# One kernel of sliding-window attention and a LoRA-expert layer: halo tables on ScalarE, another order of matmuls, loads, adds and routers

### What does this kernel compute?

```python
# attention: 32 heads of 64, windows of 512, keys of the own and the previous block
scores = q @ k^T * 64**-0.5 + bias(dist)          # difference of Gaussians by distance
scores = where((dist >= 0) & (dist < 512), scores, -1e30)
m = maximum(scores.max(-1), sink)
p = exp(scores - m); denom = p.sum(-1) + exp(sink - m)
attn = (p @ v / denom) @ Wo
x = layernorm(x + attn)
# feed-forward: dense plus 8 experts of rank 16, top 2
probs = softmax(x @ router_w^T); w = top-2 of probs, normalised
ffn = x @ weight^T + sum_e w[e] * (x @ A[e]^T) @ B[e]^T * 2
x = layernorm(x + ffn)
```

### Which lines change?

The halo tables are made by ScalarE activations instead of GpSimd, and those of the next pair in two parts, one in each block of window 1. The first unit of a block is begun at the end of the block before: whole behind the scores if a product with V stands there, and with three of its 16 matmuls (1,536 columns) ahead of the scores if not. The shares of the second unit that run ahead of the transposes change. The residual rows of tile 2 (`load_r(2)`) are issued ahead of Wo's second and third parts instead of behind them, and all three a block earlier. The adds of Wo's partial products are put at a block's end, behind the PSUM copies, and every second copy of the last pair goes to ScalarE. The second head of window 1 of pair 0 is transposed by DMA too. The routers' transposes and low-rank matmuls are spread.

```diff
@@ halo_table
-            if flagged:
-                tok = put("G", lambda g, dst=dst, src=src: g.tensor_scalar(
-                    dst, src, flg, None, ALU.add), after=after + [bias_tok[pr, hh], t_fl],
-                    mark=True)
-            else:
-                tok = put("G", lambda g, dst=dst, src=src: g.tensor_copy(dst, src),
-                          after=after + [bias_tok[pr, hh]], mark=True)
+            fn = ACT.Identity if flagged else ACT.Copy
+            bias = flg if flagged else 0.0
+            tok = put("S", lambda e, dst=dst, src=src, fn=fn, bias=bias: e.activation(
+                dst, src, fn, bias=bias), after=after + [bias_tok[pr, hh], t_fl], mark=True)
@@ by_dma
-        return hh == 1 and 0 < steps[u][0] < 15
+        return hh == 1 and 4 <= u < 120
@@ unload
-        tok = put("V", lambda v: v.tensor_copy(dst, src), after=after, mark=True)
+        if pr == 15 and c % 2:
+            tok = put("S", lambda s: s.activation(dst, src, ACT.Copy), after=after, mark=True)
+        else:
+            tok = put("V", lambda v: v.tensor_copy(dst, src), after=after, mark=True)
@@ wo_group
-        add_chunk(t, oc, k, bank, tok, 0, i1 == NI)
+        if held_adds is not None:
+            held_adds.append((t, oc, k, bank, tok, 0, i1 == NI))
+        else:
+            add_chunk(t, oc, k, bank, tok, 0, i1 == NI)
@@ the loop over blocks
-        if n == 0 and c == 0 and pr + 1 < NPAIR:
-            load_bias(pr + 1, x_tok[2][3] if pr == 0 else None)
+        if u == 0:
+            load_bias(1, x_tok[2][3])
-            if pr == 15:
-                load_r(2, "G", [wv_done[7]])
-        feed.begin(0)
         feed.run()
         feed.begin(3)
+        if n == 0 and c == 0:
+            next_tables(pr)
+        if n == 1 and pr + 1 < NPAIR:
+            new_tables(pr + 1, c // 2)
         turns = [(w, hh) for w in (u, u + 1) for hh in range(2) if not by_dma(w, hh)]
-        share = {2: (0.3, 0.35), 4: (0.2, 0.25, 0.25, 0.2)}[len(turns)]
+        share = {2: (0.36, 0.38), 4: (0.25, 0.2, 0.25, 0.2)}[len(turns)]
-        if n == 0 and c == 0:
-            next_tables(pr)
-            if pr == 15:
-                load_wo(1, [wk_done[15], wv_done[7]])
-                load_wo(2, [wq_done[15], wv_done[7]])
-        if n == 1 and c == 0 and pr + 1 < NPAIR:
-            new_tables(pr + 1)
+        with_pv = bool(pending_pv) and m >= pending_pv[0][0]
...
         feed.run()
-        pv_due(m)
+        if n == 1 and c == 2 and pr + 2 < NPAIR:
+            load_bias(pr + 2)
+        if pr == 14 and n == 1 and c == 2:
+            load_r(2, "G", [wv_done[7]])
+            load_wo(1, [wk_done[15], wv_done[7]])
+            load_wo(2, [wq_done[15], wv_done[7]])
+        for add in held_adds:
+            add_chunk(*add)
+        held_adds.clear()
+        if with_pv:
+            pv_due(m)
+            feed.begin(0)
+        else:
+            feed.begin(0)
+            feed.run(1536)
+    held_adds = None
@@ routers
-    held = []
-    for t in range(4):
-        held.append((t, 0) + ffn_main(t, 0))
-        scx_transpose(t)
-    for h in held:
+    held = [(t, 0) + ffn_main(t, 0) for t in range(2)]
+    scx_transpose(0)
+    held += [(t, 0) + ffn_main(t, 0) for t in range(2, 4)]
+    scx_transpose(1)
+    for h in held[:2]:
         ffn_low(*h)
+    held.append((0, 1) + ffn_main(0, 1))
+    scx_transpose(2)
+    ffn_low(*held[2])
+    held.append((1, 1) + ffn_main(1, 1))
+    scx_transpose(3)
+    for h in held[3:]:
+        ffn_low(*h)
...
```

More of the change, by code:

```diff
@@ L335, in halo_table, with new_tables @@
             dst = f(TB[c % 2][hh] + 2 * c0, [1, c1 - c0])
-            if flagged:
-                tok = put("G", lambda g, dst=dst, src=src: g.tensor_scalar(
-                    dst, src, flg, None, ALU.add), after=after + [bias_tok[pr, hh], t_fl],
-                    mark=True)
-            else:
-                tok = put("G", lambda g, dst=dst, src=src: g.tensor_copy(dst, src),
-                          after=after + [bias_tok[pr, hh]], mark=True)
-            halo_tok[pr, hh, c] = tok
[L345 to L349, removed]
+            fn = ACT.Identity if flagged else ACT.Copy
+            bias = flg if flagged else 0.0
+            tok = put("S", lambda e, dst=dst, src=src, fn=fn, bias=bias: e.activation(
+                dst, src, fn, bias=bias), after=after + [bias_tok[pr, hh], t_fl], mark=True)
+            halo_tok[pr, hh, c] = tok
+    def new_tables(pr, c):
+        used = [ttr_tok.get((8 * pr - 6 + c, hh)) for hh in range(2)]
+        halo_table(pr, c, 0, 512 - 128 * c, True, used)
+        halo_table(pr, c, 512 - 128 * c, 640, False, used)
     def next_tables(pr):
@@ L356, in build_program @@
     load_bias(0)
-    new_tables(0)
     banks = [(psP, 0)] + [(psS[i // 3], 512 * (i % 3)) for i in range(6)]
@@ L573, in build_program @@
     left = [4] * 8
+    held_adds = []
     def add_chunk(t, oc, k, bank, tok, which, whole=True, part=(0, 512), slot=None):
@@ L795, in build_program @@
     U = len(steps) - 2
+    for c in range(2):
+        new_tables(0, c)
+    window_work(0)
+    feed.begin(0)
     for u in range(0, U + 1, 2):
@@ L798, in build_program @@
         m = u // 2
-        if n == 0 and c == 0:
-            window_work(pr)
         if n == 1 and c == 0:
@@ L827, in build_program @@
                 load_wo(0, width=512)
-        feed.begin(0)
+            if pr + 1 < NPAIR:
+                window_work(pr + 1)
         feed.run()
         feed.begin(3)
+        if n == 0 and c == 0:
+            next_tables(pr)
+        if n == 1 and pr + 1 < NPAIR:
+            new_tables(pr + 1, c // 2)
         turns = [(w, hh) for w in (u, u + 1) for hh in range(2) if not by_dma(w, hh)]
-        share = {2: (0.3, 0.35), 4: (0.2, 0.25, 0.25, 0.2)}[len(turns)]
+        share = {2: (0.36, 0.38), 4: (0.25, 0.2, 0.25, 0.2)}[len(turns)]
         if c == 2:
             pending_pv.append((m + (2 if by_dma(u, 1) else 1), pr, n))
-        if n == 0 and c == 0:
-            next_tables(pr)
-            if pr == 15:
-                load_wo(1, [wk_done[15], wv_done[7]])
-                load_wo(2, [wq_done[15], wv_done[7]])
-        if n == 1 and c == 0 and pr + 1 < NPAIR:
-            new_tables(pr + 1)
+        with_pv = bool(pending_pv) and m >= pending_pv[0][0]
         for w, hh in turns:
@@ L845, in build_program @@
             feed.run(8192 * share[turns.index((w, hh))])
-            if (w, hh) == turns[-1] and not (pending_pv and m >= pending_pv[0][0]):
+            if (w, hh) == turns[-1] and not with_pv:
                 feed.run()
@@ L850, in build_program @@
         feed.run()
-        pv_due(m)
-    for _ in range(3):
+        if n == 1 and c == 2 and pr + 2 < NPAIR:
[11 more added lines that the diff above has]
+        else:
+            feed.begin(0)
+            feed.run(1536)
+    held_adds = None
+    feed.run()
+    for _ in range(2):
         feed.begin()
@@ L883, in build_program @@
         router(t)
-    held = []
-    for t in range(4):
-        held.append((t, 0) + ffn_main(t, 0))
-        scx_transpose(t)
-    for h in held:
-        ffn_low(*h)
[L890 to L900, removed]
+    held = [(t, 0) + ffn_main(t, 0) for t in range(2)]
[3 more added lines that the diff above has]
+    for h in held[:2]:
+        ffn_low(*h)
+    held.append((0, 1) + ffn_main(0, 1))
[5 more added lines that the diff above has]
+        ffn_low(*h)
+    rest = [(t, oc) for oc in range(1, 4) for t in range(4)][2:]
+    for idx, (t, oc) in enumerate(rest):
+        ffn_low(t, oc, *ffn_main(t, oc))
+        if idx < 8:
+            y_transpose(4 + idx // 2, idx % 2)
+        if idx in (2, 4, 6, 8):
+            router(3 + idx // 2)
+        if idx >= 8:
+            scx_transpose(idx - 4)
+    for oc in range(2):
+        held = ffn_main(4, oc)
+        scx_transpose(6 + oc)
+        ffn_low(4, oc, *held)
     for t in range(4, 8):
         for oc in range(4):
-            if (t, oc) != (7, 3):
+            if (t, oc) not in ((4, 0), (4, 1), (7, 3)):
                 ffn_low(t, oc, *ffn_main(t, oc))
```

### What does the profiler show before the change?

How to read it: one execution, slowest core, us unless ns; L and a number is a source line. 1 busy time by engine, 2 the same in 40 slices (tenths; PEclk the granted TensorE clock), 3 DMA queues, 4 the chain that set the end, 5 groups by cost and what they waited for, 6 DMA issues and landing times.

```text
span 935.9 us, 17958 instructions; the slowest of 8 cores (928.2 to 935.9 us)
## 1 busy us (share of the span) xinstructions
PE 852.4 (91%) x5897; PEld 479.3 (51%) x5897; DVE 533.2 (57%) x1336; ACT 370.9 (40%) x786; POOL 257.4 (27%) x425
## 2 busy tenths in 40 slices
PE   3588899999999999999999999998479999899996
PEld 1255465565556646656556556563234455354443
DVE  1036566665666666656666667666254536455644
ACT  2124455554555455545555555454010332041000
POOL 6124424743262271343543523313000000000000
PEclk9899899999999999999999999999679999999998
DMA  9997398996695875767849719528909375001312
GB/s 125 161 168 103 44 132 91 139 153 85 61 143 66 98 111 72 110 80 111 110 44 153 103 39 152 108 37 133 225 3 215 109 151 113 1 1 51 155 66 91
DMA packets 115915, 96.23 MB, mean 103 GB/s; under 512 B 80080, under 2 KB 103632, under 8 KB 114288
## 3 DMA queue, kind: packets, MB, share of 16 engines
q0 software_dynamic: 32544, 53.52, 38.0%
q1 hardware_dynamic: 83280, 41.55, 25.9%
HBM read 117.53 MB, written 8.49 MB: 135 GB/s over the span
## 4 chain that ended last, share of the span: by engine, by line
PE 69%; DMA 8%; DVE 8%; ACT 7%; issue 7%; POOL 1%; DVEq 0%; ACTq 0%; POOLq 0%
PE psS L671 9%; PE psS L556 8%; PE psP L415 8%; PE psS L415 8%; PE psS L397 6%; PE psT L513 5%; ACT sb L489 5%; PE psS L384 5%; PE psS L452 5%; DMA sb<-xt 5%; PE psP L384 4%; PE psT L536 4%; DMA sb<-xr 3%; DVE sb L467 3%; PE psP L397 2%
## 5 line engine op out<-in xcount | busy, mean ns | idle before, releaser
L467 DVE CUSTOM_DVE_ANT_0 sb<-psS,sb 128x640 f32<-128x640 f32 x256 | 219.7, 883 | 144.8 <-PE psS L452 113.9
L489 ACT ACTIVATE sb<-sb 128x641 bf16<-128x641 f32 x256 | 213.2, 833 | 100.3 <-DVE sb L467 92.9
L384 PE MATMUL psP<-sb 128*128 128x512 bf16 x496 | 115.8, 386 | 15.2 <-DMA sb<-xt 15.2
L526 DVE COPY sb<-psT 128x640 bf16<-128x640 bf16 x144 | 70.7, 491 | 92.9 <-PE psT L513 92.9
L341 POOL COPY sb<-sb 128x256 f32<-128x256 f32 (+1 forms) x128 | 46.0, 387 | 266.3 <-DVE sb L467 238.8
L337 POOL TENSOR_SCALAR sb<-sb 128x512 f32<-128x512 f32 (+1 forms) x64 | 90.0, 1413 | 91.2 <-DMA sb<-gscr 81.2
L501 DVE TENSOR_SCALAR sb<-sb 128x640 bf16<-128x640 bf16 x256 | 97.9, 423 | 13.8
L671 PE MATMUL psS<-sb 128*128 128x512 bf16 (+1 forms) x464 | 102.9, 376 | 0.0
L513 PE MATMUL psT<-sb 128*128 128x128 bf16 x720 | 65.3, 222 | 36.6 <-DVE sb L501 17.2
L556 PE MATMUL psS<-sb 128*128 128x512 bf16 x417 | 97.6, 391 | 0.1
L415 PE MATMUL psS<-sb 128*128 128x256 bf16 x736 | 91.0, 273 | 0.0
(11 more groups left out here) (111 smaller groups left out, 783.4 us busy)
## 6 DMA issues: line engine op xcount, KB each, us to landing
sb<-gscr SPq DMA_DIRECT2D x32, 320.0 KB, 10.2
sb<-wt POOLq DMA_DIRECT2D x4, 2048.0 KB, 14.4
sb<-wv POOLq DMA_DIRECT2D x56, 128.0 KB, 10.5
sb<-wk POOLq DMA_DIRECT2D x56, 128.0 KB, 11.0
sb<-wq POOLq DMA_DIRECT2D x56, 128.0 KB, 13.7
y<-sb SPq DMA_DIRECT2D x14, 512.0 KB, 3.2
sb<-xt POOLq DMA_DIRECT2D x12, 512.0 KB, 39.7
sb<-wo POOLq DMA_DIRECT2D x12, 512.0 KB, 22.5
```

Of the source, the lines that this page charges most:

```text
L384: tok = put("T", lambda t, i=i: t.matmul(bank_ap(bank, [1, 512]), b(WK[pr % 2] + i * 128, [1, 128]), b(XT[blk] + i * 512, [1, 512]), start ...
L467: tok = put("V", lambda v: v.tensor_tensor_reduce(out=f(SX[hh], [1, 640]), in0=p(psS[hh], T1 if c % 2 else T0, [1, 640]), in1=f(table, [1, ...
L489: e_tok[u, hh] = put("S", lambda s: s.activation(b(pslot(u, hh), [1, 641]), f(SX[hh], [1, 641]), ACT.Exp, bias=f(st + 4 * hh + 2, [1, 1]), ...
L526: tok = put("V", lambda v: v.tensor_copy(dst, src), after=after, mark=True)
```

### What were the times without the change?

| what | value |
|---|---|
| median of 3 runs | 940.47 us |
| the profiled execution's own time | 937.5 us |
| its span, slowest core (of 928.2 to 935.9 us) | 935.9 us |
| TensorE busy | 852.4 us, 91% |
| VectorE busy | 533.2 us, 57% |
| ScalarE busy | 370.9 us, 40% |
| GpSimd busy | 257.4 us, 27% |
| halo tables: L337 x64, L341 x128 | 90.0 and 46.0 us, mean 1413 and 387 ns |
| exponent L489 on ScalarE, 641 columns | mean 833 ns |
| normalisation L501 on VectorE, x256 | mean 423 ns |
| TensorE waits before the transposes L660 (routers), all | 4.0 us for L664, 1.4 us for L642 |
| TensorE waits for the first loads of x (L384) | 15.2 and 8.4 us |
| stretch 280 to 374 us | TensorE busy 91.66 of 94 us, ScalarE 50.84, granted clock 1.00 |

### Faster or slower?

The kernel now needs 2.6% less time.

The changed kernel took 915.48 us (median of 4 runs), the kernel before 939.83 us beside it. The ratio is 0.9738, with a 95% interval of 0.9719 to 0.9757, so it is 2.4% to 2.8% faster. One of the four executions had the cores of one die at a lower clock and is left out of the ratio.

The account below looks back on a forecast made before the run. TensorE was taken to bound the kernel, busy 91.66 of 94 us in the middle pairs. Gains of 14 (waits) + 5 (clock) + 4 (routers) + 2 (middle pairs) = 25 us take 940 to 915 us, range 904 to 928 us.

Parts of the forecast that it names:

- the main mechanism: Last pair: VectorE stood 11.1 us before a Wo add awaiting residual rows, so TensorE waited; early rows remove nearly all 14.9 us.
- 4 for the routers: Before the routers' transposes at L660: spreading them removes most of waits of 4.0 and 1.4 us, 4 us gained.
- 2 for the middle pairs: Middle pairs: two opposing effects on TensorE's waits were counted as 0.1 us a pair, 2 us in all.
- The term for that pair: Last pair: 14 us from removed TensorE waits plus 5 us from faster matmuls at a higher clock.
- 14 us of waits: Last pair: nearly all of TensorE's 14.9 us in three waits behind a late PSUM copy goes, counted as 14 us.
- 5 us of clock: Last pair: granted clocks of 0.63 and 0.79 cost some 8 us of slower matmuls, 5 us expected back.
- less interference from GpSimd: Middle pairs: with GpSimd idle, two normalisations need no longer take 1.26 us, and the 0.30 us wait behind them goes.
- less cover behind the scores: Middle pairs: three matmuls (0.64 us) ahead of the scores leave less work to hide the bias, exponent and normalisation chain.
- The strongest way to the other side: Some 30 blocks: ScalarE tables and shorter cover cost TensorE over 0.9 us each, 28 us and more, ending at 944 us.
- The clock's part: Last pair: the hole went with granted clocks of 0.63, then 0.79; of some 8 us of slower matmuls, 5 return.

### Why was the prediction right, and which terms were off?

The forecast was 915 us, with faster at 0.94, and the kernel took 915.48 us. The direction and the main mechanism were right. That the total came within 0.5 us is luck, because the terms were off in both directions. In the sum 19 us were for the last pair, 4 for the routers and 2 for the middle pairs. On the median core the last pair gave 11.0 us and the routers' stage 2.9 us. The middle pairs gave 5.1 us and the start of the pairs 2.1 us, for which nothing was counted. Another 3.7 us came from no stage: the slowest core's distance from the median core shrank by 1.4 us, and the profiled run of before was 2.3 us faster than that kernel's median.

The stages are taken between marks that both programs have, the starts of ScalarE's copies behind four of the products with V, as medians of the 8 cores. The runs that put single parts back were made on another chip, where the kernel before took 935.63 us, and are compared by these stages.

**The main cause is the last pair, above all the load of the residual rows.** The forecast named it: VectorE stood before a Wo add whose residual rows had been queued behind 8 MB of Wo, and TensorE stood behind VectorE. The last pair took 69.5 us before and 58.5 us after, 11.0 of the 20.7 us by which the median core's span fell. With only the loads put back it took 66.3 us, with only the adds put back 60.9 us, with both 69.5 us again. So in the changed kernel the early loads are worth 7.8 to 8.6 us and the adds behind the copies 2.4 to 3.2 us; the rest of the change does nothing on balance there. The 8 us hold beside the units that now come earlier, which also bring the add that needs the rows forward by 7.6 us (28.0 to 20.4 us from the start of the last pair). That the loads do most was shown a second way: with them late and the adds held, VectorE again waited 11.6 us for the rows, and TensorE stood 8.7 us ahead of the scores instead of the transposes. It is the order of the loads that counts, by the changed kernel's own trace: tile 2's rows, ahead of Wo, landed 5.5 us after their issue, and tile 3's rows, behind it, 27.8 us after theirs.

**The term for that pair was mis-sized: 14 us of waits and 5 us of clock were forecast, 19 us, and 11.0 us came** (13.6 us on the slowest cores, 72.4 to 58.8 us). Two steps were wrong.

The first took the waits of the slowest core for those of all. The other cores had waited 8.1 to 11.4 us for the rows, and the last pair had taken 67.9 to 72.4 us; this is 2.6 us of the miss.

The second took the waits that go, and the clock with them, as the gain, and looked for no new wait. On the slowest cores TensorE's waits behind the PSUM copies did fall from 14.9 to 1.5 us, as forecast. Its whole idle time fell only from 21.0 to 13.1 us, because its other idle time rose from 6.1 to 11.6 us. Its busy time fell by 5.7 us, but 3.6 us of that are a unit of 16 matmuls that is no longer run in this stage, so the clock gave back an estimated 2 us and not 5.

That unit is part of the cause. The change also moved every unit one slot forward, into an empty slot of pair 0, and the last pair then lacked one. In its third block, with no dense work between the transposes, TensorE waited 5.3 us in five pieces and the clock fell to 0.80 again. With that slot left empty as before the last pair took 56.8 us instead of 58.5 us, with 16 matmuls more in it, and the three stages behind the start took 3.2 us less. A part of the change that the forecast didn't mention thus cost 3 us.

**The middle pairs were expected to give 2 us and gave 5.1 us** (486.2 to 481.1 us). The two sides of that term were less interference from GpSimd and less cover behind the scores. TensorE's waits there on the slowest cores, before:

```profile
PE psT L513 <- DVE sb L501: 8.8, 17, 0.8
PE psT L513 <- ACT sb L489: 1.4, 4, 0.5
PE psS L452 <- ACT sb L423: 0.4, 1, 0.4
```

and after:

```profile
PE psT L508 <- DVE sb L496: 2.5, 12, 0.2
PE psS L379 <- DVE sb L462: 1.6, 7, 0.2
PE psS L392 <- DVE sb L462: 1.4, 6, 0.2
```

That is 10.6 us against 5.5 us, while the stretch was 4.6 us shorter on these two cores and 5.1 us on the median. TensorE's whole idle time fell by 3.1 us there, since gaps too short to be listed grew, and its busy time by 1.5 us. Of the 21 waits for the normalisation or the exponent before, 20 stood behind a normalisation that ran beside a GpSimd table. The timeline has such a pair of normalisations at 1.26 us, others at 0.68 us. After the change the longest wait of this kind is 0.2 us. A price is seen too: 3.0 us in 13 new waits of dense matmuls for a bank that VectorE has not yet read. The forecast left the two sides nearly even, and the price was smaller than that. The page on the memory, "SBUF — State Buffer" of the Trainium skill, section "Who interferes with whom", says that VectorE in its two-port modes and GpSimd lock each other out of a shared port pair, and that ScalarE waits for nobody. By that rule the trace agrees in both: 1.26 against 0.68 us for two normalisations, and 833 ns before and 835 ns after for the exponent. Neither the tables back on GpSimd nor the three matmuls ahead of the scores left out has a measured time. So the share of each in the 5.1 us rests on the traces, and that GpSimd's silence made it is likely and not shown.

**ScalarE took the tables without harm**, as forecast: its busy time in the middle pairs rose from 261 to 320 us of some 485 us, and no wait of TensorE for it was listed there. The tables took 76.2 us in 16 pairs, 4.8 us a pair where 4 were estimated. The strongest way to the other side, over 0.9 us lost in each of 30 blocks, did not come.

**The routers were expected to give 4 us.** Behind the last product with V the time fell by 2.9 us, from 236.4 to 233.5 us, with the same 1,227 matmuls. TensorE's waits before the routers' transposes fell from 5.4 to 1.6 us, as forecast, but 2.6 us of new ones came before low-rank matmuls and a router, so all waits went only from 5.4 to 4.2 us. Its busy time fell by 1.6 us at a clock of 0.99 for 0.98. This part was not run alone.

**Not counted at all was the start of the pairs**, 47.9 to 45.8 us from pair 0 to pair 1, although a unit more is run there. The same change without that unit took 45.0 us there, so the unit isn't what gained it; which part did was not tried.

The clock's part was right in kind. In the last pair of the kernel before the granted clock was 0.63 and 0.79 in the two stretches with the hole, and 16 dense matmuls in a row take 3.63 us at 2.4 GHz and 5.79 us where the clock is still low for a part of them (both in the last pair of the changed kernel). "TensorE: Matmul & The Clock Gate" in the Trainium skill, section "What's actually happening", lists 1.2 and 2.4 GHz as the two states of the clock. The trace agrees with that, since the product with V takes 1.28 us at full clock and 2.35 us behind the waits.

### What carries over to other kernels?

Load what an in-order engine needs first ahead of the large loads that are needed later. One load of 1 MB behind 8 MB of Wo cost some 8 us on the median core and over 6 us on each, and a later place of the instruction that waits for it mainly changed who stood still. When work that fills gaps is moved to an earlier gap, look at the gap it came from. Here TensorE needed the filler most where a chain of VectorE and ScalarE sets the pace, and without it paid in waits and in clock. A wait that goes is not yet a gain: ask what TensorE will wait for next. Take the sum from the median core as well as from the slowest, since the wait for this load differed from core to core.

### What did the runs show of the hardware?

- The median of a stage repeats within 0.1 us from run to run (481.0 and 481.1 us for the middle pairs in four kernels with the same program there; the cores of the changed kernel spread over 1.3 us). The time to the first mark spread from 90.3 to 93.0 us over the cores of one run, and its median by up to 2.0 us between runs (90.1 to 92.1 us). That this goes with the first loads was not tested.
- A stretch with more matmuls ran shorter: 12.31 us with 75 recorded matmuls at a granted clock of 1.00, against 13.90 us with 61 at 0.80.
- How long a load of the same size takes from issue to landing depended on what stood ahead of it: 1 MB of residual rows took 5.5 us when issued ahead of eight Wo transfers, and 27.8 us behind them.
